# Four graph layers on one core: paired node order, turned net products, and another opening

### What is the reference?

```python
h = relu(layernorm(x)); x = x + L0(h)   # attention by adj: softmax weights U, U @ h, then U @ feat
h = relu(layernorm(x)); x = x + L1(h)   # relu(new_adj @ (tanh(h @ Wp + bp) @ Wg) + bg)
h = relu(layernorm(x)); x = x + L2(h)   # below
h = relu(layernorm(x)); x = x + L3(h)   # attention by adj over input2 (called y in the kernel)

def L2(h):                              # x2 is an input, it doesn't depend on h
    def net(v, eps, W, b):
        ax = adj @ v
        g = ax + (1 + eps) * ax
        for i in range(3):
            g = relu(g @ W[i].T + b[i])
        return g
    return concat(net(h, ..1), net(x2, ..2), axis=1) @ Wm.T + bm
```

### What does the change do?

Nodes are paired: partition p of a strip holds its rows 2p and 2p + 1, so that inputs and output move two rows to a descriptor, and the transposes of `adj` read every fourth half-word. In phase X the y part keeps its form at 256 columns; the x2 part is turned: the high and low parts of x2 are the stationary operand, the 256 nodes of the strip move, and both parts add up in one bank. Phase 2 does the same with `R2` (`swapped`), so its low part is no longer scaled by 4096, VectorE's `merge_0` and the transposes of `net_in` are gone, ScalarE copies the product straight into the nets' input, and layer 0 reads the stored x2 part as it is. The opening takes y's range and split by itself, interleaves the transposes of strip 0 with its products, loads x behind the rows of strip 1, and moves the small loads from ScalarE's queue to GpSimd's, behind the ranges.

```diff
-            ld(PY, tile_rows(y), "y_in")
-            ld(PX2, tile_rows(x2), "x2_in")
+            ld(by_strip(PY), two_rows(y), "y_in")
             for q in range(4):
                 rows(0, q)
-            ld(PX, tile_rows(x), "x_in")
+            for k in range(2):
+                ld(by_strip(PX2)[:, 8 * k:8 * k + 8, :], two_rows(x2)[:, 8 * k:8 * k + 8, :], f"x2_in{k}")
             for s in range(S):
                 for q in range(4 if s == 0 else 0, 16):
                     rows(s, q)
+                    if (s, q) == (1, 15):
+                        ld(by_strip(PX), two_rows(x), "x_in")
...
-                    rows = piece(q).bitcast(BF16).rearrange("p (c two) -> p c two", two=2)
+                    rows = piece(q).bitcast(BF16).rearrange("p (k c i two) -> p k i c two", k=2, i=2, two=2)
...
-                        ins = pe.transpose(ps[r % 2][:].bitcast(BF16)[:, o:o + D], rows[:, b * D:(b + 1) * D, 1], IDB[:])
+                        ins = pe.transpose(ps[r % 2][:].bitcast(BF16)[:, o:o + D], rows[:, b // 2, b % 2, :, 1], IDB[:])
...
-                for u, (it, c8) in enumerate(crossed if s in (0, S - 1) else straight):
-                    if s + 1 < S and u % 2 == 0:
-                        transpose_pair(s + 1, u // 2)
+                opened = [(k, c8) for c8 in range(8) for k in range(2)] + [(2, c8) for c8 in range(8)]
+                done = 0
+                for k, c8 in opened if s == 0 else cross if s == S - 1 else line:
+                    if done == 0 and s == F1_STRIP:
+                        f1_transposed()
+                    if s == 0 and k == 0 and c8 % 2 == 0:
+                        transpose_pair(0, c8)
+                        transpose_pair(0, c8 + 1)
+                    elif s == 0 and k == 2:
+                        transpose_pair(1, c8)
+                    elif 0 < s < S - 1 and done % 16 == 0:
+                        transpose_pair(s + 1, done // 16)
...
                     for jb in range(4 * c8, 4 * c8 + 4):
-                        ins = pe.matmul(ps[2 + 2 * (s % 2) + it][:], left(s, jb, it), RX[:, jb, :],
-                                        start=jb == 0, stop=jb == T - 1)
+                        if k < 2:
+                            ins = pe.matmul(ps[2 + 2 * (s % 2) + k][:, 0:SW], left(s, jb, k), RX[:, jb, 0:SW],
+                                            start=jb == 0, stop=jb == T - 1)
+                            done += 1
+                            continue
+                        for g in range(2):
+                            ins = pe.matmul(ps[BANK_X[s == S - 1]][:, 0:SW], RX[:, jb, SW + g * D:SW + (g + 1) * D], strip_block(s, jb),
+                                            start=jb + g == 0, stop=jb + g == T)
+                            done += 1
...
-            def net_in(s):
-                pe.wait_ge(sm("ev_free_2"), s + 1)
...
+                    source = EVn[:, s % 2, :] if l == 0 and j == 1 else NETS[:, l, j * SW:(j + 1) * SW]
+                    ins = pe.matmul(ps[5 + l % 2][:, j * SW:(j + 1) * SW], W8T[:, 3 * j + l, :], source, start=True, stop=True)
...
+            def swapped(s, u):
+
+                for jb in range(2 * u, 2 * u + 2):
+                    for g in range(2):
+                        ins = pe.matmul(ps[BANK_2[s % 2]][:, 0:SW], R2[:, jb, g * D:(g + 1) * D], strip_block(s, jb),
+                                        start=jb + g == 0, stop=jb + g == T)
+                if u == 15:
+                    ins.then_inc(sm("prod_2"), 1)
...
-                return {2: first_in(s - 1), 5: layer(s - 1, 0), 8: layer(s - 1, 1), 10: row(s - 2), 11: layer(s - 1, 2),
-                        14: last_out(s - 1)}
+                return {2: layer(s - 1, 0), 5: layer(s - 1, 1), 8: row(s - 2), 9: layer(s - 1, 2), 13: last_out(s - 1)}
...
-            def merge_0(s):
-                dve.wait_ge(sm("prod_2"), 2 * s + 2)
-                if s > 0:
-                    dve.wait_ge(sm("net_ps0"), s)
-                split_sums(T4[:, 0:2, :], BANKS_2[s % 2]).then_inc(sm("ev_free_2"), 1)
...
-                act.wait_ge(sm("net_ps0"), s + 1)
-                A(NETS[:, 0, :], ps[4][:], ACT.Copy).then_inc(sm("net_sb0"), 1)
+                act.wait_ge(sm("prod_2"), s + 1)
+                A(NETS[:, 0, 0:SW], ps[BANK_2[s % 2]][:, 0:SW], ACT.Copy).then_inc(sm("net_sb0"), 1)
```

More of the change, by code:

```diff
@@ L42 @@
 BANKS_1 = ((4, 5), (6, 7), (0, 1))
-BANKS_2 = ((2, 3), (0, 1))
+BANK_2 = (2, 0)
+BANK_X = (6, 7)
 BANKS_3 = ((2, 3), (0, 1))
@@ L241, in build @@
         feat_d, x1_d, xb_d, xc_d = (dram(n, [128, T, D]) for n in ("feat_s", "x1_s", "xb_s", "xc_s"))
-        ax_d = dram("ax_s", [128, S, 2, 2, D])
+        ax_d = dram("ax_s", [128, S, 2, SW])
         ra_d = dram("ra_s", [128, 16, RW], F16)
@@ L246, in build @@
         tile_rows = lambda t: t.rearrange("(t p) d -> p t d", p=128)
+        two_rows = lambda t: t.rearrange("(s p i) d -> p s (i d)", p=128, i=2)
+        flat = lambda q: q.rearrange("p i d -> p (i d)")
+        by_strip = lambda q: q.rearrange("p (s i) d -> p s (i d)", i=2)
+        adj_rows = adj.rearrange("(s p i) n -> s i p n", p=128, i=2)
         f1row = lambda k: f1_d[k].rearrange("t p -> (t p)")
@@ L268, in build @@
         left = lambda s, jb, it: ATf[:, s * SB + jb * SW + it * D:s * SB + jb * SW + (it + 1) * D]
+        strip_block = lambda s, jb: ATf[:, s * SB + jb * SW:s * SB + (jb + 1) * SW]
         pair = lambda s: slice(2 * s, 2 * s + 2)
@@ L312, in _ @@
             load_ra(1)
-            xt = tile_rows(x)
+            xt = two_rows(x)
             def load_h(s):
@@ L317, in load_h @@
                     sp.wait_ge(sm("feat_ready"), s - 1)
-                ld(XIN[:, s % 2, :, :], xt[:, pair(s), :], f"xin{s % 2}")
+                ld(flat(XIN[:, s % 2, :, :]), xt[:, s, :], f"xin{s % 2}")
             def store_a(s):
@@ L340, in _ @@
             sp.wait_ge(sm("feat_stored"), 16 * S)
-            h0t = tile_rows(h0)
+            h0t = two_rows(h0)
             def load_b(s):
@@ L346, in load_b @@
                     sp.wait_ge(sm("xin_free_b"), s)
-                ld(XIN[:, 0, :, :], xt[:, pair(s), :], "xin_b")
+                ld(flat(XIN[:, 0, :, :]), xt[:, s, :], "xin_b")
                 ld(XIN[:, 1, :, :], feat_d[:, pair(s), :], "xin_b")
-                ld(XIN[:, 2, :, :], h0t[:, pair(s), :], "xin_b")
+                ld(flat(XIN[:, 2, :, :]), h0t[:, s, :], "xin_b")
             load_b(0)
@@ L387, in load_2 @@
                 if s >= 2:
-                    sp.wait_ge(sm("net_ps0"), s - 1)
-                ld(EVn[:, s % 2, :, :], ax_d[:, s, :, 1, :], f"ax_in{s % 2}")
+                    sp.wait_ge(sm("net_ps1"), s - 1)
+                ld(EVn[:, s % 2, :], ax_d[:, s, 1, :], f"ax_in{s % 2}")
                 if s >= 2:
@@ L424, in load_3 @@
                 ld(XIN[:, 0, :, :], xc_d[:, pair(s), :], "xin_3")
-                ld(XIN[:, 1, :, :], ax_d[:, s, :, 0, :], "xin_3")
-            ot = tile_rows(out)
+                ld(XIN[:, 1, :, :].rearrange("p i d -> p (i d)"), ax_d[:, s, 0, :], "xin_3")
+            ot = two_rows(out)
             load_3(0)
@@ L436, in _ @@
                 sp.wait_ge(sm("out_ready"), s + 1)
-                ld(ot[:, pair(s), :], ST32[:], "out_stored")
+                ld(ot[:, s, :], flat(ST32), "out_stored")
             sp.wait_ge(sm("out_stored"), 16 * S)
@@ L494, in _ @@
             pool.nop().then_inc(sm("consts_made"), 1)
-            pool.wait_ge(sm("ranges_made"), 2)
-            pool.partition_all_reduce(COL[:, AMY:AMX + 1], SM[:, 3:5], 128, bass.bass_isa.ReduceOp.max)\
-                .then_inc(sm("ranges_all"), 1)
+            for k in range(2):
+                pool.wait_ge(sm("ranges_made"), k + 1)
+                pool.partition_all_reduce(COL[:, AMY + k:AMY + k + 1], SM[:, 3 + k:4 + k], 128, bass.bass_isa.ReduceOp.max)\
+                    .then_inc(sm("ranges_all"), 1)
+            a0c = a0.rearrange("(k d) o -> k (d o)", k=2)
+            for k, src in enumerate((a0c[0, :], a0c[1, :], a2.rearrange("d o -> (d o)"))):
+                ld(A3[:, k, :], src.partition_broadcast(128), "a3_in")
+            ld(COL[:, C0:C0 + 5], temp.partition_broadcast(128), "w_in")
+            ld(WP[:], w_proj, "w_in")
+            ld(WG[:], w_gcn, "w_in")
+            ld(COL[:, KE1:KE1 + 1], eps1.partition_broadcast(128), "w_in")
+            ld(COL[:, KE2:KE2 + 1], eps2.partition_broadcast(128), "w_in")
+            ld(col(BP), b_proj.rearrange("(d o) -> d o", o=1), "w_in")
+            for j, b in enumerate((b1, b2)):
+                for l in range(3):
+                    ld(COL[:, B6 + 3 * j + l:B6 + 3 * j + l + 1], b[l, :].rearrange("(d o) -> d o", o=1), "w_in")
             pool.wait_ge(sm("var_made"), 1)
@@ L558, in _, with scales @@
             red(SM[:, 3:4], PY, AX.XY, ALU.max, apply_absolute_value=True).then_inc(sm("ranges_made"), 1)
[L559 to L565, removed]
-                v.do(ts(w.bitcast(I32), w.bitcast(I32), EXP_BITS, None, ALU.bitwise_and))
```

(191 more changed lines are left out.)

17 lines of the change are left out of this document (9 added, 8 removed).

### What does the profiler show before the change?

One profiled execution on the slowest core, in us unless ns is written; L12 is line 12 of the kernel. 1 busy time (PEld: TensorE's weight loads), 2 busy tenths in 40 slices (PEclk: granted clock), 3 DMA queues, 4 the chain that ended last, 5 costly groups with the idle time before them and its releaser, 6 DMA issues. The chain is left out here.

```text
span 1395.7 us, 26820 instructions
## 1 busy us (share of the span) xinstructions
PE 1302.2 (93%) x10793; PEld 1041.0 (75%) x10793; DVE 929.5 (67%) x2982; ACT 501.2 (36%) x834; POOL 71.6 (5%) x92
## 2 busy tenths in 40 slices
PE   1899899999999999999999999998799999999996
PEld 0455455555888888888888888886677778788885
DVE  3789978896666665544544435444877787978784
ACT  2745345552223232377677652113233331000000
POOL 0200001000000000000100101100000000000000
PEclk9999999999999999999999999999999999999998
DMA  9768789874101000311111131120011000211110
GB/s 261 246 210 269 259 307 332 271 259 138 35 31 50 24 24 17 101 32 31 47 31 32 46 105 39 39 101 23 24 35 35 28 24 16 61 32 46 31 43 17
DMA packets 96624, 130.94 MB, mean 94 GB/s; under 512 B 10448, under 2 KB 55280, under 8 KB 95472
## 3 DMA queue, kind: packets, MB, share of 16 engines
q1 hardware_dynamic: 92480, 120.24, 26.5%
q0 software_dynamic: 1856, 8.60, 1.8%
q10 hardware_dynamic: 2160, 0.34, 0.2%
HBM read 105.85 MB, written 23.30 MB: 93 GB/s over the span
## 5 line engine op out<-in xcount | busy, mean ns | idle before, releaser
L1580 PE MATMUL ps<-RR,GH 128*128 128x264 f16 (+1 forms) x3072 | 689.0, 275 | 5.0 <-DVE GH L1005 2.7
L1580 PE MATMUL ps<-RR,AT 128*128 128x264 f16 (+1 forms) x3072 | 688.9, 275 | 0.0
L1580 PEld LDWEIGHTS ps<-RR,GH 128*128 128x128 fp8e4 x3072 | 301.0, 98 | 48.8 <-issue 4.3
L1580 PEld LDWEIGHTS ps<-RR,AT 128*128 128x128 fp8e4 x3072 | 300.9, 98 | 43.8
L1562 PE MATMUL ps<-RR,AT 128*128 128x512 f16 x1024 | 245.8, 385 | 6.1 <-DVE EV L616 6.1
L1655 PE MATMUL ps<-RR,AT 128*128 128x256 f16 x2048 | 241.4, 274 | 0.4 <-DVE BUF L868 0.4
L1655 PEld LDWEIGHTS ps<-RR,AT 128*128 128x128 fp8e4 x2048 | 201.7, 99 | 31.8 <-issue 0.7
L1342 ACT ACTIVATE AT<-ps 128x1024 uint8<-128x1024 bf16 x128 | 130.5, 1024 | 151.0 <-PE ps L1538 151.0
L650 DVE TENSOR_SCALAR STG<-F1R,F2N 128x256 uint8<-128x256 f32 x640 | 174.8, 348 | 0.0
L1562 PEld LDWEIGHTS ps<-RR,AT 128*128 128x128 fp8e4 x1024 | 96.3, 99 | 102.0 <-DVE EV L616 6.4
L1395 ACT ACTIVATE EV<-ps 128x264 f32<-128x264 f32 x128 | 42.6, 384 | 282.4 <-PE ps L1580 250.2
(11 more groups left out here) (217 smaller groups left out, 1087.5 us busy)
## 6 DMA issues: line engine op xcount, KB each, us to landing
STG<-in_adj_dram SPq DMA_DIRECT2D x128, 256.0 KB, 3.9
BUF<-in_adj_dram SPq DMA_DIRECT2D x128, 256.0 KB, 3.8
r_s<-AT POOLq DMA_DIRECT2D x8, 528.0 KB, 6.1
RR<-r_s SPq DMA_DIRECT2D x2, 2112.0 KB, 8.2
ax_s<-EV SPq DMA_DIRECT2D x16, 256.0 KB, 4.1
BUF<-in_x_dram SPq DMA_DIRECT2D x32, 128.0 KB, 2.3
ra_s<-AT POOLq DMA_DIRECT2D x1, 2112.0 KB, 8.2
RR<-ra_s SPq DMA_DIRECT2D x2, 1056.0 KB, 5.1
```

The costliest lines, as they stand in the source:

```text
L1580: ins = pe.matmul(ps[banks[it][g]][:, 0:width], left(s, jb, it) if g else GHf[:, s % 2, o:o + D], right[jb // 16][:, jb % 16, g * width:(g ...
```

### How long did it take before?

| | before |
|---|---|
| median time | 1396.11 us |
| the profiled execution's own time, and its span | 1397.46 us, 1395.7 us |
| TensorE (PE) busy | 1302.2 us |
| VectorE (DVE) busy | 929.5 us |
| ScalarE (ACT) busy | 501.2 us |
| X products, L1562, 1024 of 128x512 | 245.8 us busy |
| products of phases 1 and 2, L1655, 2048 of 128x256 | 241.4 us busy |
| turning `adj`, L1538, 1024 transposes | 42.9 + 41.3 us busy |
| net transposes, L1698, 32 + 32 | 7.2 + 6.4 us busy |
| net layers, L1704, 192 | 51.3 us busy |

### What was predicted before the run?

TensorE was taken to bound the kernel nearly throughout, busy 1302.2 of 1395.7 us. 1396 less 25 us in phase 2 plus 3 us in the opening gave 1374; the prediction was 1375 us, range 1361 to 1389.

### What happened to the run time?

Run time went up by 0.76%.

The change made the kernel slower by 0.8%: 1407.62 us median (1405.02 to 1409.07, six runs) against 1395.93 us of the kernel before on the same chip. The ratio is 1.0076, 95% interval 1.0062 to 1.0090. The forecast was 1375 us.

What follows compares the result with a forecast made beforehand.

Steps and rivals of the forecast that it cites:

- the 25 counted: Phase 2: 16 us saved in the steady strips plus 9 us in the first strips, 25 us in all.
- 3 were counted: Opening: x expected at about 54 us, so VectorE's chain to the scores ends some 3 us later, 3 us lost.
- 1.45 us saved on each of eleven, 16 us: Phase 2, steady strips of about 12.4 us: net transposes and their wait for VectorE's merge go, saving 16 us.
- 9 us won beside them: Phase 2, first strips: the second net chain no longer waits for a merge queued behind a normalisation, 9 us saved.
- The X products keep their columns: Phase X: 64 products of 512 columns per strip become 128 of 256, so no time change was counted.
- The strongest way to slower: Transposes reading every fourth half-word take twice 0.61 us per eight; 128 groups add 78 us, 1452 us; slower at all: 0.07.

### Why was the prediction wrong?

The main cause of the slower time is the late load of x. It was put behind the 16 row loads of strip 1, went out at 45.77 us, and held VectorE idle for 16 us; the scores that strip 2 waits for came at 93.35 instead of 86.97 us. With x loaded one strip earlier and nothing else changed the kernel took 1395.47 us, level with the 1395.9 us before, against 1407.62. The main cause that the expected gain did not come is a new wait in phase 2: layer 0 of the net waits for a copy that stands behind a norm in ScalarE's queue. With the copy put ahead of the norm the kernel took 1390.72 us. With both edits it took 1378.46 us, which is inside the range forecast for the change as it was, but by luck: against the kernel before, phase 2 then gains 16.4 us instead of the 25 counted, and phase a starts 4.3 us earlier instead of 3 later.

Added up from the traces of the change as it was: of the 25 us counted in phase 2, 0.3 came (212.8 us before, 212.5 after); the opening lost 6.4 us where 3 were counted; and phase X behind it lost 2.4 where nothing was counted.

Point by point:

- *TensorE bounds the kernel, and what can be won lies in its idle time in phase 2 and the opening.* Right; the late load of x and the copy behind the norm lie there, and taking each away gave 12.2 and 16.9 us. Between the two places nothing moved: from the first product of phase a to that of phase 1 the traces of the kernel before, of the changed kernel and of its four variants all have 471.0 us.
- *In the steady strips of phase 2 the transposes and their wait end the path, 1.45 us saved on each of eleven, 16 us.* This step failed: nothing was saved, a strip took 12.82 us instead of 12.43. The step took the work off the path and assumed that the next thing was ready. In fact the strip is a loop: last net product, VectorE's addition and statistics, GpSimd's power, ScalarE's norm, ScalarE's copy, layer 0, two more layers, last product. The way back is 4.8 us (1056.49 to 1061.31) and the way forward 8.0, together the 12.82 us of the strip. A strip's 64 products run in 16 units of four. Before, the transposes stood at unit 2 and layer 0 at unit 5, so the copy, behind the norm there too, had twelve products' time before layer 0 needed it; the change took out the transposes and moved layer 0 up to unit 2, which used that slack up. With the layers back at the old spacing, a loop shorter by two units, a strip took 11.95 us and the kernel 1399.43. With the copy ahead of the norm it took 11.43, TensorE being busy for 11.39 of them: even then 1.0 us is saved on a strip, not 1.45.
- *ScalarE's queue was not looked at.* The diff showed the copy now waiting for the product alone, and I read it as free to run then. The Trainium skill, "PSUM — Partial Sum Buffer", section "Engine vs sequencer instructions", says that the queues of ScalarE, VectorE and GpSimd are strictly first in, first out; the trace agrees: the copy started right behind the norm, 3.5 us after the start of the row of matmuls whose first twelve it needs, and 1.5 us after it once the norm was put behind the copy. ScalarE had nothing to do in the 4.33 us ahead of that norm.
- *In the first strips VectorE's coding sets the pace and the waits for the attention row mostly stay, with 9 us won beside them.* Right in kind, too high in size. These waits stand at the last net product; they were 8.5 us before and 4.8 in the changed kernel, and with the copy put ahead of the norm they grew to 10.8. From the first product of phase 2 to the fifth of its sixteen last net products it is 84.9 us before, 81.2 in the changed kernel and 79.3 with the copy ahead, so 3.7 and 5.6 us were won of the 9. The ten strips behind took 124.8, 128.2 and 114.3 us.
- *Strip 2 can't start earlier, since it waits for the scores, whose chain needs x; x at about 54 us, 3 us lost.* The mechanism was right, the size was off: x landed at 57.9 us, 12.1 us after its load went out, and strip 2 started 6.4 us later. The clock adds little to the difference: behind this wait, from 93.35 to 98.00 us, it was granted at 0.50, the 1.2 GHz level, and sixteen products of 256 columns took 3.62 us instead of 1.91; but before it was at 0.59 from 87 to 91 us, behind a wait of 2.77 us, and with x loaded one strip earlier sixteen products behind a wait of 3.94 us took 3.62 us too, at a granted 0.50 (81.03 to 85.70 us).
- *The X products keep their columns, so nothing is counted.* Nearly right. One step of eight transposes and its products is 2.173 us before (16 steps from 104.33 to 139.10) and 2.194 after (16 steps from 103.30 to 138.40), the products in it 1.91 instead of 1.89, as sixteen matmuls of 256 columns replace eight of 512. Over eight steps in each of fourteen strips that is 2.4 us. Strip 2 to phase a did take 2.4 us longer (256.3 us against 253.9), but that the two agree is in part chance, since other waits in this stretch vary: with x loaded one strip earlier and the same products it took 254.6 us.
- *The strongest way to slower: the transposes with the wider stride take twice their time.* It did not happen, eight take 0.61 us in both traces. The Trainium skill, "SBUF — State Buffer", section "Door 1: The DMA port swizzle (why `[64,N]` ≈ `[32,N]`)", says that a read keeps full bandwidth with two accesses to each line of 16 bytes, which every fourth half-word still gives. The trace agrees for the time of the transposes but not for the weight loads that read these rows: their median went from 98 to 113 ns. They run beside the matmuls, which took 219 ns at the median either way.

### What carries over to other kernels?

When work comes off the path, write down the loop that is left, with every engine's queue in it, and ask which instruction now stands first in line: a wait that was covered by the removed work shows only then. In a queue that is worked off in order, put what the bottleneck engine waits for ahead of what is needed later (here 16.9 us). And when an opening is reordered, look at each load for the serial work that hangs on it: x, with 35.4 us of VectorE's work behind it, belonged ahead of rows of `adj` that came in time behind it as well (here 12.2 us).

### What did the runs show of the hardware?

- Which operand of a product moves and which is stationary made no difference in phase 2: 1024 of 128x256 with fp8 blocks moving and f16 parts stationary had a mean of 276 ns, against 274 ns for the 2048 products of phases 1 and 2 with fp8 stationary.
- With two rows to a descriptor y was there sooner, at 9.13 us instead of 15.05. The order of the loads changed too (x2 no longer follows y directly), so the two effects are not told apart here.
- The cost of the clock behind a wait did not grow with the wait: sixteen products took 3.62 us, at the 1.2 GHz level, behind 15.5 us of waiting for the scores and also behind 3.94 us, against 1.91 us at the 2.4 GHz level. The granted clock was 0.50 in both stretches.
- A wider stride made TensorE's weight loads slower but not the transposes: 128x128 blocks of bf16 read at 8 bytes apart instead of 4 took 113 ns to load at the median instead of 98, and eight transposes 0.61 us in both kernels.
